# A two-layer graph network: groups of two chunks in layer 1, and the ranking of its edges beside layer 0's gathers

## What was changed

Layer 1 gets groups of two chunks, as layer 0 has: two chunks are summed in PSUM and added once, 464 additions in 928 chunks. Its rows go to a ring of sixteen buffers (eight more lie in memory that is free by then), its one-hots to sixteen as well, and its loops take 32 chunks a turn. The ranking of layer 1 is done for one tile ahead of layer 0 and for the other 48 beside its first 96 gathers, one tile for each group; the placing moves to the 832 chunks after that, so that it ends with the last chunk of layer 0. The packing of layer 0's table now runs without the ranking between its steps; its tail is one copy a tile, out of a packed array. ScalarE clears the first 28 tiles' sums after the packing and VectorE the other 21.

```diff
@@ -32,7 +32,7 @@
     EC = -(-(-(-E // P)) // U) * U
     EFULL, EREST = E // EC, E - E // EC * EC
 
-    GROUP = (2, 1)
+    GROUP = (2, 2)
     GROUPS = [-(-(-(-E // (P * g)) + T - 1) * g // U) * U // g for g in GROUP]
 
...
@@ -108,7 +108,12 @@
         w_hot = where[0:WP, :, :].bitcast(f32).rearrange("p a c -> p (a c)")[:, 0:WB * GROUPS[0]].rearrange(
             "p (b c) -> p b c", b=WB)
         MB = PB
-        RB = 3
+        RB = (3, 2)
+        ACT_CLEARS = 4
+        RANKING = CHUNKS[0] // U - EC // U
+        RIDE = U // GROUP[0]
+        AHEAD = T - RANKING * RIDE
+        assert 1 <= AHEAD <= MB
         HC = EC // 2
...
@@ -122,27 +127,36 @@
...
-        idx_ring = sb("idx_ring", [P, U], i32)
-        loc_ring = sb("loc_ring", [P, U], f32)
+        idx_ring = sb("idx_ring", [P, 2 * U], i32)
+        loc_ring = sb("loc_ring", [P, 2 * U], f32)
...
-        apart = sb("apart", [P, SB, P], f16)
+        HB = 4
+        apart = sb("apart", [P, 2 * HB, P], f16)
...
-        PAIR = [0, 1, 2] * 5 + [1]
-        assert len(PAIR) == U
-
-        def pair_before(k):
-
-            return next(d for d in range(1, U + 1) if PAIR[(k - d) % U] == PAIR[k])
+        PAIR = [0, 1, 2, 0, 1, 2, 0, 1]
+        G1 = GROUP[1]
+        assert len(PAIR) * G1 == U and CHUNKS[1] % (2 * U) == 0
+
+        def pair_before(q):
+
+            return next(d for d in range(1, len(PAIR) + 1) if PAIR[(q - d) % len(PAIR)] == PAIR[q])
+
+        wide = flat[:, D:7 * D].bitcast(f16)
+        rest = edges[:, :, :].bitcast(f16).rearrange("p a c -> p (a c)")
+        rows1 = [rows[:, k, :] for k in range(GB)] + [wide[:, k * TW:(k + 1) * TW] for k in range(5)]
+        rows1 += [g_loc[0][:].bitcast(f16)[:, 0:TW], g_idx[0][:].bitcast(f16)[:, 0:TW], rest[:, 4 * D:4 * D + TW]]
+        assert len(rows1) == U and 5 * TW <= 12 * D and 4 * D + TW <= 4 * EC
...
             pool.wait_ge(s_scale, 1)
-            with pool.Fori(0, T // BATCH) as i:
+            nc.gpsimd.tensor_copy(tail[:, :, 0], scale[:]).then_inc(s_pack, 1)
+            nc.gpsimd.tensor_copy(tail[:, :, 1:2].bitcast(bf16),
+                                  inv[:].rearrange("p (t o) -> p t o", o=1).to_broadcast([P, T, 2])).then_inc(s_pack, 1)
+            pool.wait_ge(s_pack, 2)
+
+            def tails(i, first=False):
                 for k in range(BATCH):
-                    pool.wait_ge(s_high, BATCH * i + k + 1)
-                    nc.gpsimd.tensor_copy(rows[:, k, 2 * D:2 * D + 2].bitcast(f32), scale[:, ds(BATCH * i + k, 1)])
-                    nc.gpsimd.tensor_copy(rows[:, k, 2 * D + 2:2 * D + 4].bitcast(bf16)[:, 0:1],
-                                          inv[:, ds(BATCH * i + k, 1)])
-                    nc.gpsimd.tensor_copy(rows[:, k, 2 * D + 2:2 * D + 4].bitcast(bf16)[:, 1:2],
-                                          inv[:, ds(BATCH * i + k, 1)]).then_inc(s_tail, 1)
+                    if not first:
+                        pool.wait_ge(s_tab[k], 16 * i)
+                    nc.gpsimd.tensor_copy(rows[:, k, 2 * D:2 * D + 4].bitcast(i32),
+                                          tail[:, ds(BATCH * i + k, 1), :].rearrange("p o c -> p (o c)").bitcast(i32)).then_inc(s_tail, 1)
+            tails(0, first=True)
+            with pool.Fori(1, T // BATCH) as i:
+                tails(i)
             for layer in range(2):
...
 
-                gathers(0, first=(layer == 0))
-                with pool.Fori(1, CHUNKS[layer] // U) as i:
-                    gathers(i)
+                def far_gathers(i, first=False):
+                    for k in range(2 * U):
+                        n = 2 * U * i + k
+                        if k % H == 0:
+                            pool.wait_ge(s_idx, chunk0(1) // H + 2 * U // H * i + k // H + 1)
+                        if not (first and k < U):
+                            used = chunk0(1) + n - U + 1
+                            if not isinstance(used, int):
+                                used = pool.to_reg(used)
+                            pool.wait_ge(s_sel, 2)
+                            pool.wait_ge(s_mm, used)
+                        nc.gpsimd.indirect_dma_start(
+                            out=rows1[k % U], out_offset=None, in_=tables[1][:, :],
+                            in_offset=bass.IndirectOffsetOnAxis(ap=idx_ring[:, k:k + 1], axis=0),
+                        ).then_inc(s_row[k % U], 16)
+
+                if layer == 0:
+                    gathers(0, first=True)
+                    with pool.Fori(1, CHUNKS[0] // U) as i:
+                        gathers(i)
+                else:
+                    pool.wait_ge(s_mm, chunk0(1))
+                    far_gathers(0, first=True)
+                    with pool.Fori(1, CHUNKS[1] // (2 * U)) as i:
+                        far_gathers(i)
 
             pool.wait_ge(s_deg, 2)
...
+            def bin_rank(layer, b):
 
                 s = lists[layer]
                 halves = "p (h c) -> p h c"
-                for b in range(T):
-                    dve.wait_ge(s["used"], T + b + 1)
-                    pair = ps[:, 2 * (b % RB):2 * (b % RB) + 2, 0:HC]
-                    V.tensor_tensor(pos.rearrange(halves, h=2), pos.rearrange(halves, h=2), pair, ALU.max).then_inc(s["max"], 1)
-                    if b + MB < T:
-                        make_mask(s, T + b + MB, b + MB)
-                    if beside is not None:
-                        beside(b)
-                    dve.wait_ge(s["max"], b + 1)
+                dve.wait_ge(s["used"], T + b + 1)
+                if b:
+                    dve.wait_ge(s["max"], b)
+                at = 2 * (b % RB[layer])
+                V.tensor_tensor(pos.rearrange(halves, h=2), pos.rearrange(halves, h=2), ps[:, at:at + 2, 0:HC],
+                                ALU.max).then_inc(s["max"], 1)
+                if b + MB < T:
+                    make_mask(s, T + b + MB, b + MB)
+
+            def places(layer):
+
...
-            positions(1, beside=low)
...
+            for b in range(AHEAD):
+                bin_rank(1, b)
+            for t in range(T):
+                low(t)
+            hand_over(0, 0, 0)
+            dve.wait_ge(s_low, T)
+            V.memset(acc[:, ACT_CLEARS * BATCH:T, :], 0.0).then_inc(s_zero, T // BATCH - ACT_CLEARS)
...
                     if k == H and not last:
                         hand_over(layer, i + 1, 0)
                         dve.wait_ge(s_idx, (layer * CHUNKS[0]) // H + 2 * i + 2)
-                    if place:
-                        spots(i, k, first)
+                    if place is not None:
+                        spots(place, k, isinstance(place, int) and place == 0)
                     hot(layer, i, k, first and layer == 0)
+                    if rank and k % g == g - 1:
+                        bin_rank(1, AHEAD + RIDE * i + k // g)
                     if k % g == 0 and k // g >= 2:
                         add(layer, i, k // g - 2, first and layer == 0)
                     elif k % g == 0 and not first:
...
-                    hand_over(0, 0, 0)
...
-                    chunks(0, 0, first=True, place=True)
-                    with dve.Fori(1, EC // U) as i:
-                        chunks(0, i, place=True)
-                    with dve.Fori(EC // U, iters - 1) as i:
-                        chunks(0, i)
-                    chunks(0, iters - 1, last=True)
+                    for i in range(RANKING):
+                        chunks(0, i, first=(i == 0), rank=True)
+                    places(1)
+                    chunks(0, RANKING, place=0)
+                    with dve.Fori(1, EC // U - 1) as c:
+                        chunks(0, c + RANKING, place=c)
+                    chunks(0, iters - 1, last=True, place=EC // U - 1)
...
+                for b in range(AHEAD if layer else T):
+                    rank_bin(layer, b)
                 pe.wait_ge(s["list"], 1)
+
+            def rank_bin(layer, b):
+                s, depth = lists[layer], RB[layer]
+                pe.wait_ge(s["mask"], T + b + 1)
+                if b >= depth:
+                    pe.wait_ge(s["max"], b - depth + 1)
+                for n in range(3):
+                    for h in range(2):
+                        cols = slice(h * HC, (h + 1) * HC)
+                        bank = ps[:, 2 * (b % depth) + h, 0:HC]
+                        if n == 0:
+                            mm(bank, tri_mark[:], mask[(T + b) % MB][:, cols], start=True, stop=False)
+                        else:
+                            last = mm(bank, pick[b // PICK][:, b % PICK, :], (start_hi, start_lo)[n - 1][:, cols],
+                                      start=False, stop=(n == 2))
+                last.then_inc(s["used"], 1)
...
+            def row_sums(i, first=False, turn=(None, None), product=(None, None)):
+                for r in range(2):
+                    for k in range(U):
+                        n = 2 * U * i + U * r + k
+                        q = k // G1
```

(184 more changed lines are left out.)

## The program it belongs to

```python
N, D, E = 6250, 512, 106250           # edges both ways and self loops; dst sorted
# layer 0: sums the projected rows of src over dst
agg = segment_sum((x @ W_l.T + b_l)[src], dst, N)
x = layernorm(x + agg / max(deg, 1) + x @ W_r.T)
# layer 1: the other way round, sums the rows of dst over src
neigh = segment_sum(x[dst] @ W_neigh.T + b_neigh, src, N) / max(deg, 1)
h = x + relu(x @ W_self.T + b_self + neigh)
x = layernorm(x + layernorm(h) * gamma + beta)
```

## The kernel as it stood

| What | Before |
|---|---|
| Time, median of 3 runs (lowest to highest) | 3182.01 us (3180.21 to 3183.02) |
| Profiled execution: its time, its span | 3180.83 us, 3179.1 us |
| Share of the span busy: PE, DVE, POOL, ACT | 82%, 73%, 61%, 40% |
| Gathers in all, mean of one on POOL | 1808, 961 ns |
| Chunks of layer 0 and of layer 1 | 928 and 880 |
| VectorE additions to the sums, layer 0 and layer 1 | 464 of 685 ns, 880 of 689 ns |
| First gather of layer 0 | at 213.79 us |
| Chain that ended last, by engine | PE 49%, DMA 13%, DVE 13%, issue 11% |

### Its profile

How to read it: one execution, slowest core, us unless ns; L and a number is a source line. 1 busy time by engine, 2 the same in 40 slices (tenths; PEclk the granted TensorE clock), 3 DMA queues, 4 the chain that set the end, 5 groups by cost and what they waited for, 6 DMA issues and landing times.

```text
span 3179.1 us, 59926 instructions
## 1 busy us (share of the span) xinstructions
PE 2614.8 (82%) x11552; PEld 1172.1 (37%) x11552; DVE 2320.6 (73%) x5186; ACT 1272.7 (40%) x3461; POOL 1950.6 (61%) x2117
## 2 busy tenths in 40 slices
PE   4889999999999999669999777777767666666987
PEld 2224444444444444225445322222222222222443
DVE  7989999999999999545555566656666666664777
ACT  0344444444444444002222244334343444432676
POOL 0237777777777777750000177777777777775664
PEclk9569999999999999769999898989999999975999
DMA  5247777777777777853333488888888888877665
GB/s 189 86 135 204 207 205 205 206 206 203 206 202 206 205 204 206 246 161 100 99 99 106 143 242 248 249 244 246 250 249 247 249 250 249 248 220 176 220 226 187
DMA packets 232877, 638.18 MB, mean 201 GB/s; under 512 B 38024, under 2 KB 38854, under 8 KB 232836
## 3 DMA queue, kind: packets, MB, share of 16 engines
q0 software_dynamic: 144640, 475.92, 53.2%
q1 hardware_dynamic: 87716, 160.50, 14.9%
q10 hardware_dynamic: 480, 1.28, 0.1%
HBM read 560.42 MB, written 77.13 MB: 201 GB/s over the span
## 4 chain that ended last, share of the span: by engine, by line
PE 49%; DMA 13%; DVE 13%; issue 11%; DVEq 9%; ACT 3%; POOL 1%; ACTq 0%; POOLq 0%
PE ps L925 47%; DMA rows<-table,idx_ring 13%; DVEq L776 6%; DVE acc L715 2%; DVE acc L781 2%; DVE where L736 2%; DVE onehot L702 1%; DVE spot L730 1%; DVEq L709 1%; POOL rows L460 1%; PE ps L1090 1%; PE ps L1093 1%; ACT put L1183 1%; DVEq L781 1%; DVE idx_ring L693 1%
## 5 line engine op out<-in xcount | busy, mean ns | idle before, releaser
L460 POOL DMA_INDIRECT rows<-table,idx_ring x1808 | 1738.3, 961 | 610.1 <-issue 346.9
L925 PE MATMUL ps<-rows,onehot 128*128 128x512 f16 (+1 forms) x5424 | 1148.2, 328 | 397.0 <-DVE acc L781 177.8
L781 DVE TENSOR_TENSOR acc<-acc,ps 128x513 f32 x880 | 606.6, 689 | 422.6 <-PE ps L925 242.6
L925 PEld LDWEIGHTS ps<-rows,onehot 128*128 128x128 bf16 x5424 | 486.9, 101 | 1137.5 <-DVE acc L781 501.9
L925 PE MATMUL ps<-where,put 128*128 128x440 f16 x3328 | 753.0, 348 | 66.7 <-ACT put L1183 66.5
L1182 ACT ACTIVATE put<-spot,flat 128x128 f16<-128x128 f16 x832 | 324.3, 390 | 562.8 <-DVE spot L730 424.0
L925 PE MATMUL ps<-w_b,flat 128*128 128x512 f32 x784 | 420.4, 650 | 2.1
L1236 ACT ACTIVATE onehot<-apart,row_unit 128x512 bf16<-128x512 f16 x220 | 158.8, 722 | 637.3 <-PE ps L925 637.1
L736 DVE TENSOR_SCALAR where<-iota_chunk,hi_ring 128x880 f16<-128x880 f16 x832 | 388.7, 467 | 0.0
L925 PEld LDWEIGHTS ps<-where,put 128*128 128x128 f16 x3328 | 263.6, 96 | 324.4 <-DVE where L736 70.9
L925 PE MATMUL ps<-w_a,flat 128*128 128x512 f32 x784 | 360.3, 603 | 22.6 <-ACT flat L1251 22.6
(11 more groups left out here) (183 smaller groups left out, 1716.6 us busy)
## 6 DMA issues: line engine op xcount, KB each, us to landing
rows<-table,idx_ring POOLq DMA_INDIRECT x1808, 3.8
table<-rows SPq DMA_DIRECT2D x98, 257.0 KB, 3.1
h_scratch<-rows SPq DMA_DIRECT2D x49, 256.0 KB, 2.0
flat<-h_scratch SPq DMA_DIRECT2D x49, 256.0 KB
hb_scratch<-flat SPq DMA_DIRECT2D x49, 256.0 KB, 4.6
u_scratch<-flat SPq DMA_DIRECT2D x49, 256.0 KB, 4.0
rows<-h_scratch SPq DMA_DIRECT2D x49, 256.0 KB, 2.7
flat<-hb_scratch SPq DMA_DIRECT2D x49, 256.0 KB, 3.5
```

What stands on the lines that cost most here:

```text
L460: nc.gpsimd.indirect_dma_start(out=rows[:, k % GB, :], out_offset=None, in_=tables[layer][:, :], in_offset=bass.IndirectOffsetOnAxis(ap=id ...
L781: V.tensor_tensor(tile_acc, tile_acc, part, ALU.add).then_inc(s_acc, 1)
L925: return nc.tensor.matmul(*args, skip_group_check=True, **kw)
```

## Measured

New time over old: 1.0142, so slower.

| | Before | After |
|---|---|---|
| Median | 3181.71 us (10 runs) | 3225.38 us (8 runs, 3214.38 to 3246.02) |
| Ratio, 95% interval | | 1.0142 (1.0120 to 1.0163) |
| Profiled execution: time, span | 3180.83, 3179.1 us | 3240.28, 3238.6 us |
| First gather of layer 0 | 213.79 us | 154.64 us |
| Last gather of layer 0 | 1403.81 us | 1360.03 us |

The change made the kernel slower by 1.4%, 44 us by the medians. The profiled execution is one of the longer ones (60 us over that of before), so its table shows where the time went rather than the exact amounts. Layer 1 began 38 us earlier, and its sums took 1222.0 us from the first gather to their end where they had taken 1125.2: 97 us more. From there to the end nothing moved (242.4 and 243.1 us).

A forecast was written before the change was run, and what follows sets the result against it. The prediction took layer 1 to be bound by GpSimd's issue of gathers, 1.25 us each. It summed 3182 + 66 (layer 1) - 17 (layer 0) = 3231 us, range 3200 to 3264.

The forecast's parts named there:

- A gather costs its issue, whatever the ring of row buffers holds: Layer 1, GpSimd: each gather of 128 rows costs 1.25 us of issue; 48 added chunks cost 60 us more.
- The rival by which sixteen buffers would have brought 1.04 us a chunk: Layer 1: eight rows set the pace, sixteen fill the DMA; some 145 us less, about 3020 us; chance of faster 0.07.
- Halving the additions frees nothing: Layer 1, VectorE: waits for additions are slack, so halving the additions frees nothing on GpSimd's path.
- The padding costs a little more than its issue, 6 us: Layer 1's padding, all index 0: at 150 GB/s a gather takes 1.75 us, so 6 us are added beyond issue.
- Layer 1 takes 66 us more: Layer 1: 60 us more issue for 48 added chunks plus 6 us for slow padding.
- The packing runs alone, and layer 0 starts 58 us sooner: Ahead of layer 0: without the ranking, 0.9 us a tile and 13 us for clearing; first one-hot about 58 us sooner.
- The ranking beside 96 gathers costs 31 us, 1.58 us a chunk in place of 1.26: Layer 0, VectorE: 1.45 us a pair on top of one-hots and addition, about 1.58 us a chunk, +31 us.
- The weights come later, 6 us: Layer 0: weights loaded later cost 6 us, which with 4 us for the places add 10.
- 17 us were forecast: Layer 0's net gain: start about 58 us sooner, less 31 us for ranking and 10 for places and weights.

## Review

### Why the prediction was right, and what in it was not

The kernel took 3225.38 us, 1.4% more than before, where 3231 us were forecast. The main cause is the one forecast: with groups of two the list of layer 1 holds 928 chunks in place of 880, the 48 added are padding that computes nothing, and each is a gather that GpSimd has to issue. From the 880th gather of layer 1 to the 928th it took 60.0 us, 1.25 us each, as forecast. The kernel before with just these 48 chunks added took 3267.08 us (86 us more), and the changed kernel with 32 of them left out 3160.69 us, faster than before. That the sum came so near is partly luck: layer 0 gained more than forecast and layer 1 lost more, and these two errors (21 us or more, and 31) nearly cancelled.

- **A gather costs its issue, whatever the ring of row buffers holds: right.** Gathers followed each other at 1.25 us (0.95 and 0.30) with eight buffers and with sixteen. When nothing else waited, 928 of them took 1162.9 us. The rival by which sixteen buffers would have brought 1.04 us a chunk did not hold. The exception is the padding: with eight buffers GpSimd had to wait for it, and the last 48 gathers of the kernel before with the longer list took 1.69 us each. In its section "Anatomy of one DMA — SWDGE (gpsimd) path", the Trainium skill's page "DMA: Bandwidth & Descriptors" calls the cost of generating descriptors small and says that many can be emitted before it shows. This trace does not bear that out for gathers of 128 rows: each holds GpSimd for 0.95 us, how much of it for descriptors the trace does not tell, and their issue sets the pace of most of layer 1.
- **Halving the additions frees nothing: right.** VectorE's additions in layer 1 fell from 880 to 464. The first 848 gathers took 1068.7 us before and, in the changed kernel without the wait for the side load told below, 1064.2.
- **The padding costs a little more than its issue, 6 us: too small.** All of it reads row 0, and the transfers of that row ran at 158 GB/s where other rows gave 210. With the padding spread over 128 rows, at the same number of gathers, the changed kernel took 3208.17 us, 17 us less, and the sums ended 5.8 us after the last gather in place of 27.0 (13.2 in the kernel before).
- **Layer 1 takes 66 us more: too small, since a wait was overlooked.** In the profiled execution it was 97 us: 60 for the issue of the added gathers, 14 for the longer end behind the last gather, and 23 up to the 880th gather. There TensorE stood 329 us in all for the load for the side product, which went out only after the store of an earlier side product; before, it never stood for it. With the load moved ahead of that store the kernel took 3199.07 us, 26 us less, and the sums of layer 1 took 65 us more than before. The change moved the products by half a turn; which of SyncE's waits would then come late was not followed.
- **The packing runs alone, and layer 0 starts 58 us sooner: right.** The first gather moved from 213.79 to 154.64 us, 59 us. No run separates the ranking's absence from the shorter copy of the tails and the clearing moved behind the packing.
- **The ranking beside 96 gathers costs 31 us, 1.58 us a chunk in place of 1.26: wrong.** From the first gather to the 96th it was 124.9 us, against 122.3 in the kernel before and 120.1 to 120.5 in the three other changed kernels: it cost 3 us or nothing. The terms that the forecast names, 1.45 us and the durations of an addition and two one-hots (0.69 and twice 0.31), are 2.76 us a pair or 1.38 a chunk; where the rest of 1.58 comes from it does not say. Even durations added up are too much, since neighbouring operations of VectorE overlap (the next starts 0.93 us after a maximum of 1.01 us): those of a pair are 2.92 us here, and the pair takes 2.50, as long as two gathers' issue.
- **The weights come later, 6 us: right.** From the last addition of layer 0 to the first dense product it is 17.5 us in place of 10.9. Left out was that the placing gets wider with the list: layer 1 began 5.9 us later in the kernel before with 928 chunks, which is probably this.

So layer 0 gained 38 us in the profiled execution, and 49 to 54 us in the runs of three kernels with nearly the same layer 0 (17 us were forecast), and layer 1 lost more than forecast. The single costs, each measured by undoing it alone, should not be added to the microsecond. In 1040 us of the stretch with side products, where they run the same instructions, the changed kernel, the one with the padding spread and the one with the shorter list ran 804, 811 and 816 instructions on GpSimd: 12 gathers, 15 us, are scatter between executions. A kernel with both the load moved and the padding left out was not run.

### What to carry to other kernels

Where the issue of gathers sets the pace, count gathers, padding included, before counting anything that a larger group saves on other engines; rounding up to larger groups is paid in full at the price of one issue each. Give padding spread indices, or leave it out: gathers of one row repeated moved 158 GB/s where different rows gave 210, below the pace at which they were issued. When a step is moved by half a turn, follow each wait of the queue that feeds it: a load that stands behind a store waits for whatever that store waits for.

### What was not expected of the hardware

Gathers whose 128 indices are all the same moved 158 GB/s with the DMA engines busy to between 0.81 and 0.95, where gathers of different rows moved 210 GB/s at 0.75; with only the indices changed the rate was back at 210. Why one row is slower (its place in memory, or something else) was not tried. The granted clock of TensorE fell with the wait as well: over 1040 us of the stretch with side products its mean was 0.83 (1 is 2.4 GHz) with the stops of 5 to 8 us at each side load, 0.89 without them and 0.93 in the kernel before. In the padding, where matmuls waited for rows, it was at 0.50, the level of 1.2 GHz; but so it was in 20 us of the real chunks just ahead, at 210 GB/s, and in a part of the spread padding, so the slow row is not what sets it.
